# Cross-attention with vip tokens: vip keys and values made as columns, with the weights stationary, and a re-dealt warm-up

## What was changed

The vip keys and values used to be made as rows (context columns stationary, weights moving), copied to `vip_raw` by VectorE and turned by TensorE. `vip_columns` makes them turned at once, with the weights as the stationary operand and the 16 context columns moving. Around it the warm-up is dealt out anew: the last of the five `wq_lo` splits goes from GpSimd to VectorE; the vip values are made between the guides, and the text values of batch 1 behind them, in the output banks; the transfers of `wo` and `wov` are issued later; the splits of `wo` in the first unit are placed later on ScalarE and GpSimd.

```diff
@@ TensorE
-            def vip_rows(bank, w, n, made):
-                for kk in range(KC):
-                    mm = pe.matmul(bank[0:BATCHES * VIP, 0:HALF], ctx_t[0:size(kk), kk, BATCHES * ENC:],
-                                   w[0:size(kk), kk, n * HALF:(n + 1) * HALF], start=(kk == 0), stop=(kk == KC - 1))
-                mm.then_inc(made, 1)
-
-            def turn_vip(bank, chunks, turned):
+            def vip_columns(bank, w, chunks, turned):
                 n = BATCHES * VIP
-                for i, (at, m) in enumerate(chunks):
-                    mm = pe.transpose(bank[0:m, i * n:(i + 1) * n], vip_raw[:, at:at + m], ident[0:n, 0:n])
+                for i, at, m in chunks:
+                    for kk in range(KC):
+                        mm = pe.matmul(bank[0:m, i * n:(i + 1) * n], w[0:size(kk), kk, at:at + m],
+                                       ctx_t[0:size(kk), kk, BATCHES * ENC:], start=(kk == 0), stop=(kk == KC - 1))
                 mm.then_inc(turned, 1)
...
             pe.wait_ge(ld_wkv, 16 * LOADS)
-            for n in range(2):
-                vip_rows(kvip_bank[n], raw_b, n, kvip_ps)
-            pe.wait_ge(ld_ident, 16)
-            pe.wait_ge(kvip_raw, 2)
-            turn_vip(s_flat[1], list(zip(STARTS, SIZES)), kvip_turned)
+            vip_columns(s_flat[1], raw_b, [(c, STARTS[c], SIZES[c]) for c in range(CHUNKS)], kvip_turned)
...
             guide(0, 0, 2)
             guide(0, 0, 3)
-            text_values(1, 0)
-            for i in range(4, 8):
-                guide(0, 0, i)
-            text_values(1, 1)
+            pe.wait_ge(ld_wvv, 16 * LOADS)
+            vip_columns(v_flat[0], raw_a, [(e, e * P, size(e)) for e in range(3)], vvip_turned)
+            guide(0, 0, 4)
+            guide(0, 0, 5)
+            vip_columns(v_flat[0], raw_a, [(e, e * P, size(e)) for e in range(3, KC)], vvip_turned)
+            guide(0, 0, 6)
+            guide(0, 0, 7)
             pe.wait_ge(kpacked[0], 16 * KPACKS)
             guide(0, 0, 8)
             guide(0, 0, 9)
-            pe.wait_ge(ld_wvv, 16 * LOADS)
-            vip_rows(v_flat[0], raw_a, 0, vvip_ps)
-            pe.wait_ge(vlo_rdy, 3)
+            pe.wait_ge(vlo_rdy, 2)
+            text_values(1, 0)
             turn_max(0, 0)
-            vip_rows(v_flat[1], raw_a, 1, vvip_ps)
+            text_values(1, 1)
@@ TensorE, first unit
-                    pe.wait_ge(vvip_raw, 2)
-                    turn_vip(v_flat[0], [(e * P, size(e)) for e in range(KC)], vvip_turned)
@@ SyncE
-            sp.wait_ge(kvip_ps, 2)
-            load("wo", raw_b, raw_b[:, FULL], ld_wo)
             sp.wait_ge(khi_rdy, 1)
             pack_keys(0)
...
             bring_max(0, 0)
+            load("wo", raw_b, raw_b[:, FULL], ld_wo)
             pack_keys(1)
-            load("wov", raw_e, raw_r[0:REST], ld_wov)      # now in the first unit, behind load_x
@@ GpSimd
-            pool.wait_ge(wqhi_rdy, KC)
-            nc.gpsimd.tensor_tensor(wq_lo[:, FULL], raw_q[:, FULL], wq_hi[:, FULL], ALU.subtract).then_inc(wqlo_last, 1)
...
-                low_probs(j, b, 0)
+                for k in range(4):
+                    low_probs(j, b, k)
                 first_split(0)
-                low_probs(j, b, 1)
-                first_split(1)
-                low_probs(j, b, 2)
-                first_split(2)
-                low_probs(j, b, 3)
-                first_split(3)
@@ VectorE
-            vip_rows(kvip_bank[0], 0, kvip_ps, kvip_raw)
-            vip_rows(kvip_bank[1], 1, kvip_ps, kvip_raw)
             split_wq(0)
             vip_keys()
-            for kk in range(1, FULL):
+            for kk in range(1, KC):
                 split_wq(kk)
```

More of the change, by code:

```diff
@@ L192, in build @@
         vv_diag = st("vv_diag", [P, sum(map(len, VW_PARTS)), BATCHES, VIP, PAIRS])
-        vip_raw = vv_diag[0:BATCHES * VIP].rearrange("p b c k h -> p (b c k h)")[:, 0:D]
         mask_part = st("mask_part", [P, PARTS])
@@ L203, in build @@
         (ld_ident, ld_wkv, ld_wv, ld_wvv, ld_wov, ld_wo, ld_wq, ld_small, vst_zero, vst_const, ktext_ps, ktext_rdy,
-         kvip_ps, kvip_raw, kvip_turned, kraw_rdy, khi_rdy, klo_rdy, marks_rdy, pick_rdy, kdiag0_rdy, kdiag1_rdy,
-         kraw_zero, pair_zero, tail_zero, v_ps, vhi_rdy, vlo_rdy, vvip_ps, vvip_raw, vvip_turned, vv_rdy, diag_rdy, vw_ps,
-         vwhi_rdy, vwlo_rdy, wqhi_rdy, wqlo_rdy, wohi_rdy, wolo_rdy, wqlo_last) = (
+         kvip_turned, kraw_rdy, khi_rdy, klo_rdy, marks_rdy, pick_rdy, kdiag0_rdy, kdiag1_rdy,
+         kraw_zero, pair_zero, tail_zero, v_ps, vhi_rdy, vlo_rdy, vvip_turned, vv_rdy, diag_rdy, vw_ps,
+         vwhi_rdy, vwlo_rdy, wqhi_rdy, wqlo_rdy, wohi_rdy, wolo_rdy) = (
             sem(n) for n in ("ld_ident", "ld_wkv", "ld_wv", "ld_wvv", "ld_wov", "ld_wo", "ld_wq", "ld_small",
-                             "vst_zero", "vst_const", "ktext_ps", "ktext_rdy", "kvip_ps", "kvip_raw", "kvip_turned",
+                             "vst_zero", "vst_const", "ktext_ps", "ktext_rdy", "kvip_turned",
                              "kraw_rdy", "khi_rdy", "klo_rdy", "marks_rdy", "pick_rdy", "kdiag0_rdy",
-                             "kdiag1_rdy", "kraw_zero", "pair_zero", "tail_zero", "v_ps", "vhi_rdy", "vlo_rdy", "vvip_ps",
-                             "vvip_raw", "vvip_turned", "vv_rdy", "diag_rdy", "vw_ps", "vwhi_rdy", "vwlo_rdy",
-                             "wqhi_rdy", "wqlo_rdy", "wohi_rdy", "wolo_rdy", "wqlo_last"))
+                             "kdiag1_rdy", "kraw_zero", "pair_zero", "tail_zero", "v_ps", "vhi_rdy", "vlo_rdy", "vvip_turned",
+                             "vv_rdy", "diag_rdy", "vw_ps", "vwhi_rdy", "vwlo_rdy",
+                             "wqhi_rdy", "wqlo_rdy", "wohi_rdy", "wolo_rdy"))
         kpacked = [sem(f"kpacked{b}") for b in range(BATCHES)]
@@ L237, in build @@
         key_bank = [q_bank[0], q_bank[1], o_bank[0], o_bank[1], v_flat[0]]
-        kvip_bank = [v_flat[1], s_flat[0]]
-        value_bank = [o_bank[0][:], o_bank[1][:], s_flat[0], s_flat[1]]
+        value_bank = [o_bank[n][:] for _ in range(BATCHES) for n in range(2)]
         QUERY_AT = {True: (0, 1, 0, 1, 0), False: (0, 1, 0, 1, 0)}
@@ L386, in unit @@
                     load_x(j + 1, b)
+                if not has_last(j, b):
+                    sp.wait_ge(pick_rdy, 1)
+                    sp.wait_ge(kdiag0_rdy, PARTS)
+                    sp.wait_ge(kdiag1_rdy, PARTS)
+                    load("wov", raw_e, raw_r[0:REST], ld_wov)
                 if has_last(j, b):
@@ L455, in _ @@
             bring_max(0, 0)
+            load("wo", raw_b, raw_b[:, FULL], ld_wo)
             pack_keys(1)
-            sp.wait_ge(pick_rdy, 1)
-            sp.wait_ge(kdiag0_rdy, PARTS)
-            sp.wait_ge(kdiag1_rdy, PARTS)
-            load("wov", raw_e, raw_r[0:REST], ld_wov)
             def step(j, last):
@@ L498, in queries @@
                     if isinstance(u, int) and u == 0 and c == 0 and w is wq_hi and x is x_hi:
-                        pe.wait_ge(*((wqlo_last, 1) if kk == FULL else (wqlo_rdy, kk + 1)))
+                        pe.wait_ge(wqlo_rdy, kk + 1)
                     mm = pe.matmul(bank[0:m, 0:TOK], w[0:k, kk, at:at + m], x[0:k, kk, :],
@@ L671, in unit @@
                 queries(nj, nb, 0)
-                if not before:
-                    pe.wait_ge(vvip_raw, 2)
-                    turn_vip(v_flat[0], [(e * P, size(e)) for e in range(KC)], vvip_turned)
                 scores(j, b, 0)
@@ L782, in _ @@
             pe.wait_ge(ld_wv, 16 * LOADS)
-            pe.wait_ge(kraw_rdy, 1)
             text_values(0, 0)
@@ L900, in unit @@
                 last_low(2)
-                first_split(4)
+                first_split(1)
                 next_split(0)
                 low_probs(j, b, 5)
+                first_split(2)
                 low_probs(j, b, 6)
@@ L907, in unit @@
                 low_probs(j, b, 7)
+                first_split(3)
+                first_split(4)
             def step(j, last):
@@ L1012, in unit @@
                 exponentials(j, b, 0)
-                first_split(0)
                 exponentials(j, b, 1)
-                first_split(1)
                 next_queries(1)
@@ L1020, in unit @@
                 exponentials(j, b, 2)
-                first_split(2)
                 keep(j, b, 0)
                 exponentials(j, b, 3)
-                first_split(3)
+                first_split(0)
                 keep(j, b, 1)
@@ L1068, in _ @@
                         split_x(0, 1)
-            split_max(0, 0)
+                    if b == 1 and n == 0:
+                        split_max(0, 0)
             def step(j, last):
@@ L1222, in text_keys @@
                                       key_bank[c][0:SIZES[c], 0:BATCHES * ENC].rearrange("p (b k) -> p b k", b=BATCHES)).then_inc(ktext_rdy, 1)
-            def vip_rows(bank, n, made, copied):
-                dve.wait_ge(made, n + 1)
```

(15 more changed lines are left out.)

## The computation

```python
end_pos = seq - NUM_VIP               # slices: 120 text rows, 8 vip rows
enc, vip = ctx[:, :end_pos, :], ctx[:, end_pos:, :]
q  = heads(x @ Wq.T)                  # 16 heads of 36
k, v   = heads(enc @ Wk.T), heads(enc @ Wv.T)
kv, vv = heads(vip @ Wk_vip.T), heads(vip @ Wv_vip.T)
out     = sdpa(q, k, v)               # softmax(q k / 6) v
vip_out = sdpa(q, kv, vv)
return out @ Wo.T + vip_out @ Wo_vip.T + x
```

## Baseline

| | before |
|---|---|
| time, median of 3 | 526.95 us |
| profiled execution, its own time | 529.23 us |
| span of the profiled execution | 527.4 us |
| TensorE busy (matmul) | 491.7 us, 93% |
| VectorE, ScalarE, GpSimd busy | 350.0, 291.5, 293.9 us |
| mean granted clock of TensorE | 0.977 of full |

### Its profile

One profiled execution on the slowest core, in us unless ns is written; L12 is line 12 of the kernel. 1 busy time (PEld: TensorE's weight loads), 2 busy tenths in 40 slices (PEclk: granted clock), 3 DMA queues, 4 the chain that ended last, 5 costly groups with the idle time before them and its releaser, 6 DMA issues.

```text
span 527.4 us, 10958 instructions
## 1 busy us (share of the span) xinstructions
PE 491.7 (93%) x3460; PEld 451.7 (86%) x3460; DVE 350.0 (66%) x739; ACT 291.5 (55%) x585; POOL 293.9 (56%) x253
## 2 busy tenths in 40 slices
PE   6899978999999999999999999999999999997857
PEld 5485666999999999999989999999999999997857
DVE  0454367877777685959585858687777768695651
ACT  0411376847566574848484838384756556474720
POOL 2462394755647392929383838475665739272720
PEclk9979999999999999999999999999999999998878
DMA  8985265456565656555555656565656565455241
GB/s 266 360 258 135 73 197 141 124 151 177 143 174 158 160 156 163 142 154 164 160 164 152 172 135 182 147 170 152 179 142 189 141 175 145 119 141 147 70 121 47
DMA packets 34810, 83.64 MB, mean 159 GB/s; under 512 B 4866, under 2 KB 20958, under 8 KB 34022
## 3 DMA queue, kind: packets, MB, share of 16 engines
q1 hardware_dynamic: 34790, 83.39, 56.9%
HBM read 30.68 MB, written 9.44 MB: 76 GB/s over the span
## 4 chain that ended last, share of the span: by engine, by line
PE 77%; DVE 7%; DMA 6%; issue 3%; ACT 3%; SPq 2%; POOL 2%; DVEq 0%; ACTq 0%; POOLq 0%
PE q_bank L501 23%; PE o_bank L615 22%; PE v_bank L561 10%; PE q_bank L520 6%; PE s_bank L549 5%; DMA q_pack<-rows 3%; DVE o_raw L1112 3%; PE o_bank L576 2%; DMA o_all<-o_raw 2%; PE v_bank L735 1%; PE q_bank L727 1%; ACT q_hi L934 1%; DVE neg_max L1099 1%; PE s_bank L749 1%; PE o_bank L749 1%
## 5 line engine op out<-in xcount | busy, mean ns | idle before, releaser
L830 POOL TENSOR_TENSOR p_lo<-p_raw,p_hi 128x512 fp32r<-128x512 f32 x128 | 167.2, 1312 | 168.2 <-ACT p_hi L949 164.5
L501 PE MATMUL q_bank<-x_hi,wq_hi 128*117 128x256 f32 (+1 forms) x400 | 114.9, 289 | 2.5 <-DVE wq_lo L1242 2.4
L1112 DVE TENSOR_TENSOR o_raw<-v_bank,o_raw 36x512 f32<-36x512 f32 x128 | 87.5, 693 | 37.9 <-ACT o_raw L958 35.5
L501 PE MATMUL q_bank<-x_hi,wq_lo 128*117 128x256 f32 (+1 forms) x400 | 110.2, 284 | 0.0
L958 ACT COPY o_raw<-v_bank 46x512 f32<-46x512 f32 x128 | 72.6, 579 | 60.6 <-PE v_bank L561 60.5
L615 PE MATMUL o_bank<-wo_hi,ot_hi 128*128 128x288 f32 x310 | 95.0, 307 | 2.3 <-POOL ot_lo L838 2.3
L1099 DVE TENSOR_REDUCE neg_max<-q_bank 128x3 f32<-128x360 f32 (+1 forms) x160 | 88.9, 555 | 8.1 <-PE q_bank L520 5.8
L615 PE MATMUL o_bank<-wo_lo,ot_hi 128*128 128x288 f32 x310 | 90.9, 299 | 0.0
L501 PE MATMUL q_bank<-x_lo,wq_hi 128*117 128x256 f32 (+1 forms) x320 | 90.9, 284 | 0.0
L948 ACT ACTIVATE p_raw<-s_bank 128x512 f32<-128x512 f32 x128 | 76.8, 600 | 19.9 <-PE s_bank L549 12.2
L561 PE MATMUL v_bank<-p_hi,v_st 128*100 128x256 f32 x256 | 69.3, 292 | 10.4 <-DVE o_raw L1112 6.4
(11 more groups left out here) (112 smaller groups left out, 858.9 us busy)
## 6 DMA issues: line engine op xcount, KB each, us to landing
q_pack<-q_hi SPq DMA_DIRECT2D x48, 360.0 KB
x_raw<-in_xt SPq DMA_DIRECT2D x16, 640.0 KB, 6.8
resid<-in_x SPq DMA_DIRECT2D x16, 576.0 KB, 4.2
q_pack<-q_lo SPq DMA_DIRECT2D x48, 180.0 KB
out<-resid SPq DMA_DIRECT2D x15, 576.0 KB, 5.4
o_all<-o_raw SPq DMA_DIRECT2D x64, 128.0 KB
o_all<-o_raw SPq DMA_DIRECT2D x48, 64.0 KB
raw_a<-in_wk SPq DMA_DIRECT2D x4, 288.0 KB, 4.0
```

The source lines that it names most:

```text
L501: mm = pe.matmul(bank[0:m, 0:TOK], w[0:k, kk, at:at + m], x[0:k, kk, :], start=(n == 0), stop=(n == len(terms) - 1))
L830: nc.gpsimd.tensor_tensor(p_lo[:, k % RING], p_raw[:, k % RING], p_hi[:, k % RING], ALU.subtract).then_inc(plo_rdy, 1)
L1112: nc.vector.tensor_tensor(o_raw[0:HD, 2 * k:2 * k + 2, :], v_bank[k % 2][LO_AT:VC], o_raw[0:HD, 2 * k:2 * k + 2, :], ALU.add).then_inc(add ...
```

## Expected

The prediction took the kernel as bound by TensorE, busy 491.7 of 527.4 us. Keys 1, values -1 and first unit 2 summed to 2 us gained: 525.0 us, 521.5 to 528.5 in 8 of 10 cases.

## Measured

Slower: a run takes 1.0% more time than it did.

| | before | after |
|---|---|---|
| time, median of 10 runs | 527.54 us | 532.83 us (529.70 to 536.31) |
| ratio, 95% interval | | 1.0101 [1.0068, 1.0134] |
| profiled execution, its own time | 529.23 us | 536.31 us |
| span of the profiled execution | 527.4 us | 534.5 us |
| TensorE busy | 491.7 us, 93% | 502.2 us, 94% |

A forecast was written before the change was run, and what follows sets the result against it.

The forecast's parts named there:

- The term for the passes: Warm-up, vip columns: 0.10 to 0.12 us a pass, bound by weights, so 5 to 6 us for 50 passes.
- the stretch of the values: Warm-up, vip values made as columns between guides, two text values moved behind: a loss of about 1 us.
- The rival: Warm-up: short passes and waits between guides lower TensorE's clock, costing 8 us: 533 us; slower by over 1%: 0.07.
- The gain at the keys: Warm-up, vip keys: columns in 5 to 6 us instead of 6.5, VectorE's copy earlier; 1 us gained.
- The gain in the first unit: First unit: vv_diag moved into the warm-up, wo splits behind the low probabilities; about 2 us back.
- the term for the late transfers: Later loads of wo and wov: nothing was booked for them in the sum.

## Afterwards

### Why the prediction was wrong

**The main cause.** The vip columns are 100 passes that load up to 128 weight columns each and move 16. In the middle of an unbroken row of them TensorE's granted clock fell from 1.00 to 0.50 (2.4 to 1.2 GHz), for the keys and again for the values. Made as columns the 50 passes of the keys took 9.07 us instead of 6.5 us for rows, copy and turns, those of the values 8.3 instead of 5.7 us, and the text value behind them (ten passes with 288 columns each) 4.6 instead of 2.6 us. Three runs show that this is the loss of 1.0%. The columns alone, put into the kernel before, took 533.12 us, against 532.83 us for the whole change (ratios to before 1.0093 and 1.0101). The changed kernel with rows and turns put back took 526.19 us. And with the same 100 passes moving 96 columns instead of 16, more work in the same order, the clock stayed at 1.00 through them and the kernel took 527.62 us. Before took 526.75 us beside these three runs.

The Trainium skill's page "TensorE: Matmul & The Clock Gate" (section "What's actually happening") says that the ratio follows how busy the engine has been recently. Read with the profile's busy column, that would have kept the clock up: matmuls were busy for 1.00 of each microsecond while it fell. The measurement decides: here the clock did not follow the profile's busy share, and moving 96 columns a pass instead of 16 kept it up.

**The term for the passes was mis-sized, and this is the step that failed.** I took 0.10 to 0.12 us a pass from five turns with 16 columns. That was right for the passes at the full clock (nine or ten in a microsecond), but five turns last 0.6 us and can't show what fifty do. The mean was 9.07 / 50 = 0.18 us for the keys and 8.29 / 50 = 0.17 us for the values. Over the stretch of the values I booked a loss of about 1 us, for waits between the guides (the scores that serve to find the maxima); it was 5.5 us: 2.6 us in the passes, 2.0 us in the text value that ran on at the lower clock, and the rest mostly in the guides between. The waits were no part of it: with rows put back and the new order kept, the stretch took 20.4 us, as before.

**The rival was named right, its price came out by luck, and its chance was too low.** The prediction's strongest way to the other side was that short passes and waits between guides let TensorE fall to its lower clock and give 533 us; measured were 532.83 us. But the 8 us of that price were for ten microseconds of text values and guides at the lower clock. These lost some 3 us; the passes themselves lost 2.6 us at the values, and the first unit, which the price left out, 3.4 us. I gave slower by over 1% a chance of 0.07. In the profile before, the first queries had already run some 6 us at the lower clock (0.41 instead of 0.28 us a matmul, from 27.6 to 34.0 us), so a change that brings 100 short passes deserved more. I had named waits beside the short passes as the cause; the two falls inside the rows of passes came without one.

**The gain at the keys failed too, and a second error hid its size.** I booked 1 us there: 5 to 6 us of passes instead of 6.5, with the vip copy a microsecond earlier, and the four splits of the low part of the query weights (`wq_lo`) at 1.43 us each behind it, ending near 29 us. They did end at 29.1 us, but by two errors that cancel. The passes took 9.07 us, so the copy came later and not earlier, and the four splits took 2.75 us, 0.68 us each. From the first vip pass to the first text value it was 20.7 us after and 20.8 us before. The fast splits are not earned by dealing the last one to VectorE: with the columns alone and the old deal three splits took 2.08 us, since the slow passes held VectorE until GpSimd's casts were over (the casts ended at 26.1 us, the splits began at 26.4 us). With rows put back into the changed kernel the same stretch was 17.9 us. Of these 3 us 1.4 are that the last split for which TensorE waited was done earlier, and 1.5 that fewer queries ran at the lower clock (until 27.9 instead of 34.0 us). The columns of the keys ate both.

**The gain in the first unit was right and was spent.** I had forecast 2 us from moving two chains of GpSimd's work out of the way of the low probabilities, and the wait of 1.64 us for them went. But the transfer of `wov` (the vip output weights), whose place in the queue follows the warm-up's end, landed at 83.9 us, TensorE waited 2.60 us for it, and the matmuls behind ran at 0.50 of the clock, 3.22 instead of 1.67 us. I had left the queue out of the sum: the term for the late transfers stood at nothing. It is a consequence rather than a cause: with rows put back and wov still issued late, the whole kernel took 526.19 us. With the transfers of both output weights put back to their old places and the columns kept it took 535.72 us, since then ScalarE waited 4.29 us for x behind wov.

**What stays open.** With columns for the keys alone the kernel took 529.3 us, a ratio of 1.0035 [1.0008, 1.0063]. So the keys hold perhaps a third of the loss (0.35 of 0.93%, the ratio of the columns alone) and the values, with what runs behind them, the larger part. But in that run the last text value, far from the passes, ran at the lower clock (4.25 instead of 2.62 us). The same fall came with the columns alone (4.30 us, before the values' columns), where it is part of the loss, and in the kernel with rows and loads both put back, without any columns (4.36 us). What sets it off is not settled. Nor is it shown what in the 16-column passes the clock follows, only that moving 96 columns in the same passes kept it up. Whether the moves around the columns are worth anything by themselves isn't either: with rows put back the ratio was 0.9999 [0.9958, 1.0040], though the profile's span was 4.6 us shorter than before. But the execution profiled there lies below its median (524.59 against 526.19 us) and that of before above its own (529.23 against 527.54 us).

### What to carry to other kernels

Replacing passes with few weights and many moving columns by passes with many weights and few moving columns isn't priced by the weight load alone: a long row of such passes here halved the clock, for itself and for what came next. Price the row at both levels of the clock, and look whether what follows it is dense work that would pay. If such passes are needed, moving more columns than are read can be the faster way: here 96 instead of 16 won 5 us, which is the loss and no more: against rows and turns it won nothing (ratio to before 1.0004). When the end of a stage moves, follow the transfers queued behind it too: the first consumer that had a few microseconds to spare has none left.

### What the runs showed of the hardware that I had not expected

- The granted clock can fall while TensorE shows no idle time: 1.00 to 0.50 within a row of 50 passes of 16 columns, with 1.00 us of matmul in each microsecond; with 96 columns in each of the same passes it stayed at 1.00. That busy share is of overlapping records: at the full clock a pass is shown as 0.25 us long though nine or ten start in a microsecond.
- VectorE's splits and GpSimd's casts slow each other. Timelines before (first fence) and after (second), start, us, what:

```profile
24.59 4.35 DVE L1242 TENSOR_TENSOR wq_lo<-raw_q,wq_hi 128x576 fp32r<-128x576 f32 x3
...
25.47 1.46 POOL L855 CAST v_st<-v_const 128x896 fp32r<-128x896 f32 x1
...
26.88 1.46 POOL L857 CAST pick<-pick_raw 128x896 fp32r<-128x896 f32 x1
```

```profile
21.34 0.93 POOL L839 CAST v_st<-v_const 128x896 fp32r<-128x896 f32 x1 [0.54 <-POOL x_hi L808]
22.21 0.93 POOL L841 CAST pick<-pick_raw 128x896 fp32r<-128x896 f32 x1
...
26.34 2.75 DVE L1220 TENSOR_TENSOR wq_lo<-raw_q,wq_hi 128x576 fp32r<-128x576 f32 x4
```

Side by side a split took 1.43 us and a cast 1.46 us; apart from each other 0.68 and 0.93 us. The page "SBUF — State Buffer" of the Trainium skill (section "SBUF: two separate sides") says that VectorE with two inputs in SBUF and a GpSimd operation that reads SBUF exclude each other at a shared pair of ports, for a whole instruction each. The casts agree with it: the pace of both comes near the sum of their times apart (0.68 + 0.93 = 1.61 us, against 1.43 to 1.46 us). In the kernel with rows put back a cast beside one split and the start of the next took 1.62 us, near 0.93 + 0.68. But the four fast splits after the change ran beside GpSimd's first `k_diag` product from 26.53 us on and weren't slowed; the product took 4.32 us. Of it 2.56 us lie beside the splits, which leaves 1.76 us. With the columns alone it took 3.65 us, 1.90 of them beside splits, which leaves 1.75 us. So there GpSimd seems to have waited for every split, one behind the other, while with the casts the two took turns. It isn't so in every run: with rows put back four splits beside the end of a cast and this product took 3.59 us. What decides who gives way, no run here tells. I had taken the 1.43 us for the price of a split, though it held only beside the casts.
